# Diagonal recency term of half the heads moved from TensorE to GpSimd

**Trace summary.** How to read it: one execution, slowest core, us unless ns; L and a number is a source line. 1 busy time by engine, 2 the same in 40 slices (tenths; PEclk the granted TensorE clock), 3 DMA queues, 4 the chain that set the end, 5 groups by cost and what they waited for, 6 DMA issues and landing times. The chain is left out here.

```text
span 1064.5 us, 29468 instructions
## 1 busy us (share of the span) xinstructions
PE 1000.5 (94%) x10088; PEld 820.6 (77%) x10088; DVE 862.9 (81%) x1971; ACT 748.2 (70%) x1838; POOL 185.5 (17%) x322
## 2 busy tenths in 40 slices
PE   3699999999999999999999999689999999999997
PEld 2477777777777777777777777468888888888886
DVE  4688888888888888888888887268888888888886
ACT  1167777777777777777777777447777777777775
POOL 3123222232232232232231221100000000000000
PEclk8599999999999999999999999779999999999999
DMA  3422322322322322322322321101111111111111
GB/s 74 117 60 74 86 61 77 85 58 80 86 56 79 88 58 75 90 58 73 93 58 73 85 66 34 34 4 49 49 50 45 48 47 51 50 47 47 47 51 40
DMA packets 115240, 66.57 MB, mean 63 GB/s; under 512 B 74680, under 2 KB 113856, under 8 KB 115100
## 3 DMA queue, kind: packets, MB, share of 16 engines
q1 hardware_dynamic: 115100, 64.68, 22.5%
HBM read 16.90 MB, written 16.38 MB: 31 GB/s over the span
## 5 line engine op out<-in xcount | busy, mean ns | idle before, releaser
L721 DVE TENSOR_REDUCE mx<-ps_s 125x2 f32<-125x500 f32 x512 | 332.9, 672 | 88.7 <-PE ps_s L885 86.4
L565 ACT ACTIVATE pt<-ps_st 125x500 f32<-125x500 f32 x512 | 296.7, 596 | 91.3 <-PE ps_st L912 89.4
L1120 ACT ACTIVATE hid<-ps_h,b_sel 128x250 f32<-128x250 f32 x512 | 198.2, 470 | 60.1 <-PE ps_h L1260 60.1
L910 PE MATMUL ps_st<-stacks 100*125 100x250 bf16 x1024 | 232.9, 280 | 1.9 <-DMA stacks<-mxt 1.3
L885 PE MATMUL ps_s<-stacks 96*125 96x250 bf16 x1024 | 200.5, 278 | 15.8 <-DVE mx L721 10.7
L912 PE MATMUL ps_st<-bf_consts 125*125 125x125 bf16 x1024 | 198.2, 219 | 0.0
L1260 PE MATMUL ps_h<-xt_all,ws 128*128 128x250 bf16 x1536 | 186.9, 271 | 0.0
L1270 PE MATMUL ps_e<-hid_h,ws 128*128 128x250 bf16 x1024 | 185.2, 270 | 0.1
L910 PEld LDWEIGHTS ps_st<-stacks 100*125 100x125 bf16 x1024 | 139.9, 137 | 29.9 <-ACT pt L565 21.7
L1260 PEld LDWEIGHTS ps_h<-xt_all,ws 128*128 x1536 | 149.9, 98 | 16.1 <-issue 0.2
L1193 DVE TENSOR_TENSOR hid_l<-hid,hid_h 128x1000 bf16<-128x1000 f32 x128 | 153.7, 1201 | 4.4
(11 more groups left out here) (172 smaller groups left out, 1354.2 us busy)
## 6 DMA issues: line engine op xcount, KB each, us to landing
stacks<-parts SPq DMA_DIRECT2D x384, 62.5 KB, 2.6
h_rows<-h_all SPq DMA_DIRECT2D x64, 125.0 KB
h_ring<-h_rows SPq DMA_DIRECT2D x64, 125.0 KB
out_h<-out_sb SPq DMA_DIRECT2D x64, 125.0 KB
wf<-in_w SPq DMA_DIRECT2D x16, 256.0 KB, 3.4
xq_rows<-xq SPq DMA_DIRECT2D x48, 62.5 KB
xe_rows<-xe SPq DMA_DIRECT2D x48, 62.5 KB, 2.5
x_raw<-in_x SPq DMA_DIRECT2D x16, 125.0 KB, 3.3
```

Source lines behind the costliest of these rows:

```text
L565: act.activation(pt[0:P, h, :, :].rearrange("p a t -> p (a t)"), ps_st[h % 2][0:P, 0:NT * T], ACT.Exp, scale=LAMBDA).then_inc(s_exp, 1)
L721: dve.tensor_reduce(mx[0:P, h * NT:(h + 1) * NT], ps_s[h % 2][0:P, 0:NT * T].rearrange("p (a t) -> p a t", a=NT), AX_X, ALU.max).then_inc( ...
L910: pe.matmul(dst, head(1, row, h, ROWS_ALL, t * P, P), head(0, row, h, ROWS_ALL, 0, T), start=True, stop=True)
L1120: last = act.activation(hid[:, k, c, :], ps_h[2 * k + half][:, j * T:(j + 1) * T], ACT.Gelu, bias=b1_sel[:, c, k, b:b + 1])
```

**Timings so far.**

| what | value |
|---|---|
| time, median of 3 runs | 1066.88 us (1066.85 to 1067.02) |
| the profiled execution's own time | 1066.26 us |
| its span in the profile | 1064.5 us |
| TensorE busy | 1000.5 us (94%) |
| VectorE busy | 862.9 us (81%) |
| ScalarE busy | 748.2 us (70%) |
| GpSimd busy | 185.5 us (17%) |
| diagonal products (L912), first to last start | 49.8 to 672.6 us |

**Reference program.**

```python
def _L0_attn_ref(x, w_qkv, w_out, b_out):
    ...
    attn = jnp.einsum('bhqd,bhkd->bhqk', q, k) / math.sqrt(hd)
    pos = jnp.arange(seq_len)[None, :] - jnp.arange(seq_len)[:, None]
    bias = jnp.where(pos <= 0, pos.astype(jnp.float32) * math.log(RECENCY_DECAY), jnp.zeros((), dtype=jnp.float32))
    attn = jax.nn.softmax(attn + bias[None, None, :, :], axis=-1)
    out = jnp.einsum('bhqk,bhkd->bqhd', attn, v).reshape(batch, seq_len, hidden)
    return jnp.einsum('bsh,oh->bso', out, w_out) + b_out
...
h = h + _L0_attn_ref(_layernorm(h, axis=-1), L0_attn_w_qkv, L0_attn_w_out, L0_attn_b_out)
h = h + _L0_ffn_ref(_layernorm(h, axis=-1), ...)
```

**Change tried.** In heads 0, 1, 4 and 5, TensorE no longer adds the diagonal block. ScalarE's exponential of those heads leaves the term out, and GpSimd multiplies the two diagonal blocks of `pt` (2 x 125 of 500 columns) in place by a factor, the exponential of the diagonal term, which ScalarE makes once at the start. `weigh` waits for GpSimd's products of its two heads as well. GpSimd's other work of an iteration is spread over the head slots between these products.

```diff
+BY_POOL = 2
...
+        factor = sb("factor", [D, NT, P])
...
+        s_factor, s_near = sem("factors_ready"), sem("near_weighted")
...
+            def near(row, h):
+
+                pool.wait_ge(s_exp, row.count(NH, h + 1))
+                blocks = pt[0:P, h, :, :].rearrange("p a t -> p (a t)").rearrange("p (c i) -> p c i", i=P)[:, 0:4:3, :]
+                pool.tensor_tensor(blocks, blocks, factor[0:P, :, :], ALU.mult).then_inc(s_near, 1)
+
+            pool.wait_ge(s_factor, 1)
+
             def iteration(i):
                 scan, ahead, here, done = (i.plus(k) for k in (7, 6, 5, -2))
-                if begins_group(here) and here.group > 0:
-                    normed_low(here.group)
-                    parts_of_x(here.group)
-                if begins_group(scan) and scan.group > 0:
-                    differences(scan.group)
-                if done.exists:
-                    deviation(done)
-                if begins_group(ahead) and ahead.group > 0:
-                    deviation_of_inputs(ahead.group)
-                if begins_group(scan) and scan.group > 0:
-                    both_averages(scan.group)
-                if i.exists and 1 <= i.u <= 4:
-                    split_piece(i.first // L, i.u - 1)
+                for h in range(NH):
+                    if h == 0 and begins_group(here) and here.group > 0:
+                        normed_low(here.group)
+                    if h == 0 and begins_group(scan) and scan.group > 0:
+                        differences(scan.group)
+                    if i.exists and h % HG < BY_POOL:
+                        near(i, h)
+                    if h == 1 and done.exists:
+                        deviation(done)
+                    if h == 1 and begins_group(ahead) and ahead.group > 0:
+                        deviation_of_inputs(ahead.group)
+                    if h == 2 and begins_group(here) and here.group > 0:
+                        parts_of_x(here.group)
+                    if h == 5 and begins_group(scan) and scan.group > 0:
+                        both_averages(scan.group)
+                    if h == 5 and i.exists and 1 <= i.u <= 4:
+                        split_piece(i.first // L, i.u - 1)
...
+            act.wait_ge(s_bf, 16)
+            act.activation(factor[:], diag, ACT.Exp, scale=LAMBDA).then_inc(s_factor, 1)
...
                 for t in range(NT):
                     dst = ps_st[h % 2][0:P, t * T:(t + 1) * T]
-                    pe.matmul(dst, head(1, row, h, ROWS_ALL, t * P, P), head(0, row, h, ROWS_ALL, 0, T),
-                              start=True, stop=True)
-                    last = pe.matmul(dst[:, t * P:(t + 1) * P], identb[0:P, 0:P], diag[0:P, t, :],
-                                     start=False, stop=True, skip_group_check=True)
+                    last = pe.matmul(dst, head(1, row, h, ROWS_ALL, t * P, P), head(0, row, h, ROWS_ALL, 0, T),
+                                     start=True, stop=True)
+                    if h % HG >= BY_POOL:
+                        last = pe.matmul(dst[:, t * P:(t + 1) * P], identb[0:P, 0:P], diag[0:P, t, :],
+                                         start=False, stop=True, skip_group_check=True)
                 last.then_inc(s_st, 1)
 
             def weigh(row, g):
 
                 pe.wait_ge(s_exp, row.count(NH, HG * (g + 1)))
+                pe.wait_ge(s_near, row.count(2 * BY_POOL, BY_POOL * (g + 1)))
```

**Predicted.** The prediction took TensorE to bound the attention phase: 1066.9 us, less 31 for 512 removed diagonal products, plus 7 for waits on VectorE's maxima, gives 1043 us, range 1036 to 1055.

**Outcome.** Change in run time: +0.16%.

The kernel took 1068.64 us (median of 20 runs, 1067.86 to 1069.55) against 1066.86 us before (20 runs): a ratio of 1.0016, 95% interval 1.0009 to 1.0023, slower by about 1.8 us. Predicted were 1043 us, with a range of 1036 to 1055.

What follows compares the result with a forecast made beforehand.

Steps and rivals of the forecast that it cites:

- the 24 that the forecast counted: Whole kernel: 31 us gained from removed TensorE diagonal products, less 7 us for TensorE's waits for VectorE's maxima.
- The durations: Attention phase: a removed diagonal product costs TensorE 0.06 us between starts; a GpSimd product takes about 715 ns.
- the removed 31 us: TensorE in the attention phase: 512 of 1024 diagonal products removed, 0.06 us each, 0.48 us a row.
- less a quarter: Attention phase: about 7 us taken off because TensorE will wait for VectorE where its maxima already set the pace.
- GpSimd has room: GpSimd in the attention phase: products add 2.9 us a row to about 3.1, about 6 of 9.3 us.
- no new wait for the factors in front of the weighing: Before weighing: factors of heads 0, 1 (4, 5) done before exponentials of 2, 3 (6, 7), awaited anyway; no new wait.
- The way to the other side that was named: GpSimd hands deviations and averages over late; ScalarE and TensorE wait 0.6 us a row, about 1074 us; slower given 0.05.

**Why the prediction was wrong.**

The change made the kernel 1.8 us slower (1068.64 against 1066.86 us), where 24 us less were forecast. The main cause: GpSimd's products hold up short VectorE instructions in a stretch where VectorE sets the pace, and that costs 19.2 us; with the products left out and all else as changed the kernel took 1049.47 us. The second: the removed TensorE products gave 11.9 us and not the 24 that the forecast counted. By the runs, the sum is

| step | kernel | us | difference |
|---|---|---|---|
| | before | 1066.86 | |
| new order of GpSimd's other work | all diagonal products on TensorE, none on GpSimd | 1061.33 | -5.5 |
| 512 products off TensorE | diagonal of four heads left out | 1049.47 | -11.9 |
| 256 products on GpSimd | the change | 1068.64 | +19.2 |

These times come from separate groups of runs, beside which the kernel before took 1066.35 to 1067.18 us, so a difference is good to about 1 us. The traces show the same steps row by row. The distance from one copy of the router scores (`sg_all`) to the next repeats every four rows (a row is one sample), and 16 times four rows make the 64:

| kernel | us between copies, four neighbouring rows | their sum | difference x 16 |
|---|---|---|---|
| before | 9.58, 9.32, 9.52, 11.12 | 39.54 | |
| new order alone | 9.22, 9.33, 9.51, 11.12 | 39.18 | -5.8 |
| diagonal of four heads left out | 9.10, 9.09, 9.40, 10.88 | 38.47 | -11.4 |
| the change | 9.53, 9.35, 9.66, 11.15 | 39.69 | +19.5 |

The forecast's 1043 us becomes 1043 + 12.1 (the shortfall, 24 - 11.9) + 19.2 - 5.5 = 1068.8 us; 1068.64 were measured.

**The durations were right.** A diagonal product costs TensorE 0.06 us between starts, and GpSimd's product takes 673 ns (estimated: 715). Neither explains the miss.

**Wrong: that the removed 31 us lie on the bounding engine, less a quarter.** They were worth 11.9 us. The prediction did say that TensorE would wait for VectorE's maxima in some heads, but put that at 7 us; 19 were lost. TensorE's 97% busy share hid that it has one short wait for VectorE in most rows. Both engines go through eight head slots a row. Between two points of a row VectorE works without a gap: from the maxima of slot 0, for which it waits for TensorE, to the maxima for which TensorE waits in slot 4. With the new order alone, all diagonal products on TensorE (timeline; in brackets the idle time before and its releaser):

```profile
334.50 0.68 DVE L736 TENSOR_REDUCE mx<-ps_s 125x2 f32<-125x500 f32 x1 [0.42 <-PE ps_s L900]
...
338.21 0.19 PEld L900 LDWEIGHTS ps_s<-stacks 96*125 96x125 bf16 x2 [0.22 <-DVE mx L736]
```

With the products of four heads left out and none on GpSimd:

```profile
329.06 0.68 DVE L736 TENSOR_REDUCE mx<-ps_s 125x2 f32<-125x500 f32 x1 [0.30 <-PE ps_s L900]
...
332.77 0.19 PEld L900 LDWEIGHTS ps_s<-stacks 96*125 96x125 bf16 x2 [0.51 <-DVE mx L736]
```

Both times 3.71 us. TensorE did heads 1 and 4 within that stretch 0.12 us faster each, and its weight load waited 0.51 instead of 0.22 us at the end of it. Of the four heads, only what stands before the stretch (head 0) or behind it (head 5) counts in such a row. The test: without the diagonal of heads 1 and 4 alone the kernel took 1059.70 us, 1.6 under the 1061.33 of the new order alone (in the traces one row of four became shorter, 11.12 to 11.00); without that of heads 0 and 5 alone 1051.71 us, 9.6 under it. Even those two heads gave 9.6 and not the 4 x 0.06 x 64 = 15 us that full counting gives: from one copy of the router scores to the next, one of four neighbouring rows became shorter by the full 0.24 us (9.33 to 9.09) and three by half of it (9.22 to 9.10, 9.51 to 9.40, 11.12 to 11.00). In the row of 9.51, the one shown above for the new order alone, VectorE has two more scans of 0.73 us and does not wait for TensorE again before the next row's slot 0, so that head 5's part falls into a gapless stretch as well. Which wait takes the other half in the other two rows stays open.

**Wrong: that GpSimd's products are free because GpSimd has room.** The forecast counted about 6 of 9.3 us a row on GpSimd and no cost to anyone. GpSimd was indeed busy for only 57% of the time from 300 to 400 us, but that is no measure of what its work does to others. In the change, VectorE's gapless stretch:

```profile
327.61 0.68 DVE L738 TENSOR_REDUCE mx<-ps_s 125x2 f32<-125x500 f32 x1 [0.30 <-PE ps_s L902]
...
331.60 0.19 PEld L902 LDWEIGHTS ps_s<-stacks 96*125 96x125 bf16 x2 [0.78 <-DVE mx L738]
```

3.99 us instead of 3.71: 0.28 more, which nothing behind it hides, in a row where VectorE's first conversion took 0.44 instead of 0.17 us because GpSimd was multiplying head 0. The two conversions (a cast and a subtraction that split a row's maxima into bf16 parts) are longer on average by 452 - 247 and 280 - 175 ns than without the products, 310 together, or 19.8 us in 64 rows; the kernel lost 19.2. None of VectorE's other instructions between 60 and 660 us has a mean more than 2 ns longer. Two further runs bear it out. With the products' result put aside, and all diagonal work back on TensorE, the kernel took 1079.43 us, 18.1 over the new order alone. And with head 0's product made to wait until the conversions were done, these were short again and the kernel took 1056.55 us, 12 us faster than the change; the 7 us left to 1049.47 are those of a two-element `tensor_scalar` that the moved products then held up, 279 against 169 ns. That it is the SBUF port which GpSimd shares with VectorE is what the Trainium skill states on the page "SBUF — State Buffer", section "Who interferes with whom"; the trace shows the held instructions ending 0.03 us after GpSimd's.

**Not in the prediction: the new order itself.** That GpSimd's other work is spread over the head slots was taken as a condition of the change and priced at nothing; it gave 5.5 us, since it ended an older collision of the same kind in one row of four (second conversion 255 ns on average before, 175 with the new order alone; that row 9.58 us before, 9.22 after). The 1.8 us are what is left of three effects, none of them under 5 us.

**Right: no new wait for the factors in front of the weighing.** In the change no wait of TensorE between 60 and 660 us ends with GpSimd, and the weight loads of the weighing waited no longer than without the products. Waits view, the change:

```profile
PEld ps_o L948 <- ACT pt L582: 5.3, 32, 0.2
...
PEld ps_o L948 <- issue: 4.9, 29, 0.2
```

Without the products:

```profile
PEld ps_o L945 <- ACT pt L580: 5.8, 33, 0.4
...
PEld ps_o L945 <- issue: 5.2, 31, 0.2
```

**The way to the other side that was named**, GpSimd's powers and averages coming too late by 0.6 us a row, 38 us in all, is not what happened: ScalarE's wait for the powers rose from 3.1 to 8.2 us between 60 and 660 us, and with the products' result put aside it was 4.0 us while the products still cost 18.1.

**What to carry to other kernels.**

A high busy share does not make every instruction of an engine worth its time: follow one period and find the points where the engine waits, however shortly; removing work ahead of such a wait, within the other engine's gapless stretch, gains nothing. Before work moves to GpSimd, look at what VectorE runs at that moment: a short instruction with two SBUF inputs, a cast or a `tensor_scalar` from SBUF can be held for what is left of GpSimd's instruction, so place GpSimd's long ones where VectorE takes maxima from PSUM, which kept their 671 ns here. The sign is a VectorE instruction of the same shape with a longer mean (220 to 452 ns here). When a change brings a new order along with it, time the order alone.

**What the runs showed of the hardware.**

What a held instruction loses is what is left of GpSimd's: three VectorE instructions that take 0.17 us alone, a `tensor_scalar` of two elements per partition, a cast of 16 and a subtraction of 16, took 0.31, 0.44 and 0.60 us, and each ended 0.03 us after GpSimd's product of 0.67 us. VectorE's maxima, which read PSUM, stayed at 671 ns mean in the kernel without the products and in the change alike.
